# The last open wait of each compute instruction, attached to the instruction

### Which function is being tuned?

```python
Q, K, V = (split_heads(x @ W.T) for W in (Wq, Wk, Wv))
Q, K = rope(Q), rope(K)
probs = softmax(where(causal, Q @ K.T / 8, -inf))
x = layernorm(x + merge_heads(probs @ V) @ Wo.T)
h = gelu(x @ binarize(w1).T + b1)          # exact gelu
x = layernorm(x + h @ binarize(w2).T + b2)
# binarize(w) = mean(|w|, axis=1, keepdims) * sign(w)
```

### Which lines change?

Before an operation, the waits that are still open are collected, one per semaphore with the highest value. All but the last are issued as wait instructions, as before. The last is put on the instruction itself. Transfers (`dma`) keep their separate waits.

```diff
+    def _pending(self, waits, found):
+        for tok in waits:
+            if tok is None:
+                continue
+            if isinstance(tok, (list, tuple)) and tok and \
+                    isinstance(tok[0], (list, tuple)):
+                self._pending(tok, found)
+                continue
+            sem_name, val = tok
+            if val > max(self.last_wait[sem_name], found.get(sem_name, 0)):
+                found[sem_name] = val
+        return found
+
     def op(self, engname, emit, waits=()):
...
         if self.cur == engname:
-            self._waits(waits)
-            emit(self.eng[engname]).then_inc(self.sems[sem], 1)
+            pend = list(self._pending(waits, {}).items())
+            for sem_name, val in pend[:-1]:
+                self.eng[engname].wait_ge(self.sems[sem_name], val)
+                self.last_wait[sem_name] = val
+            inst = emit(self.eng[engname])
+            for sem_name, val in pend[-1:]:
+                inst._wait_ge(self.sems[sem_name], val)
+                self.last_wait[sem_name] = val
+            inst.then_inc(self.sems[sem], 1)
         return tok
```

### Where does the old version spend its time?

How to read it: one execution, slowest core, us unless ns; L and a number is a source line. 1 busy time by engine, 2 the same in 40 slices (tenths; PEclk the granted TensorE clock), 3 DMA queues, 4 the chain that set the end, 5 groups by cost and what they waited for, 6 DMA issues and landing times.

```text
span 3622.0 us, 33689 instructions; the slowest of 8 cores (3604.8 to 3622.0 us)
## 1 busy us (share of the span) xinstructions
PE 2531.8 (70%) x11026; PEld 1018.7 (28%) x11026; DVE 1007.3 (28%) x1392; ACT 1502.6 (41%) x2338; POOL 233.0 (6%) x375
## 2 busy tenths in 40 slices
PE   2996575777866977576858843119797797887976
PEld 1442121222213432121212212114343343433432
DVE  0664323222124653323131136210202202112022
ACT  0555273755842545363738826233213122122130
POOL 0000000000000000000000001111120110201101
PEclk9995666777877985667778765559898898998988
DMA  7100101000011110101010025343321322323212
GB/s 131 42 24 4 44 10 45 7 21 31 3 32 64 36 47 12 43 11 42 4 43 9 4 83 186 110 123 104 128 93 71 122 100 103 95 94 137 86 55 93
DMA packets 68825, 225.35 MB, mean 62 GB/s; under 512 B 12210, under 2 KB 16306, under 8 KB 67634
## 3 DMA queue, kind: packets, MB, share of 16 engines
q0 software_dynamic: 32960, 117.46, 11.0%
q1 hardware_dynamic: 35698, 105.74, 8.3%
HBM read 185.42 MB, written 41.94 MB: 63 GB/s over the span
## 4 chain that ended last, share of the span: by engine, by line
PE 53%; DVE 16%; ACT 12%; issue 10%; DMA 7%; another core or an unknown queue 1%; DVEq 1%; SPq 0%; POOL 0%; ACTq 0%; POOLq 0%
PE psA L593 7%; PE psB L896 6%; PE psA L928 6%; PE psE L896 6%; PE psB L563 5%; PE psE L563 5%; DMA RS<-xs 4%; PE psA L482 4%; PE psE L928 3%; PE psB L928 3%; ACT RB L616 3%; ACT RS L636 2%; DMA RW<-w 2%; ACT RB L327 2%; PE psA L604 2%
## 5 line engine op out<-in xcount | busy, mean ns | idle before, releaser
L616 ACT ACTIVATE RB<-psA,kn 128x512 bf16<-128x512 f32 (+3 forms) x1280 | 711.5, 626 | 296.9 <-PE psA L593 198.5
L593 PE MATMUL psA<-RQ 64*128 64x512 bf16 (+3 forms) x1280 | 371.7, 438 | 206.5 <-ACT RB L616 196.5
L482 PE MATMUL psA<-RW,RB 128*128 128x512 bf16 x512 | 186.7, 530 | 235.1 <-DVE RS L494 195.3
L896 PE MATMUL psB<-RW,RQ 128*128 128x512 bf16 x1024 | 266.2, 407 | 119.7 <-ACT RW L903 108.8
L947 DVE TENSOR_TENSOR RS<-psA,b2s 128x1024 f32<-128x1024 f32 x16 | 18.8, 1219 | 920.4 <-PE psE L928 920.4
L928 PE MATMUL psA<-RW 128*128 128x512 bf16 x1024 | 262.8, 379 | 7.4 <-ACT RW L903 7.4
L269 PE MATMUL psA<-RW,RB 128*128 128x512 bf16 x1024 | 230.6, 384 | 42.1 <-DMA RW<-woT 28.8
L563 PE MATMUL psE<-RB,RQ 128*65 128x512 bf16 (+3 forms) x640 | 241.0, 457 | 16.9 <-ACT RB L616 15.3
L896 PE MATMUL psE<-RW,RQ 128*128 128x512 bf16 x1024 | 250.1, 388 | 0.0
L563 PE MATMUL psB<-RB,RQ 128*65 128x512 bf16 (+3 forms) x640 | 239.9, 454 | 9.7 <-ACT RB L616 8.0
L593 PEld LDWEIGHTS psA<-RQ 64*128 64x128 bf16 x1280 | 88.3, 97 | 554.1 <-issue 540.3
(11 more groups left out here) (142 smaller groups left out, 2902.2 us busy)
## 6 DMA issues: line engine op xcount, KB each, us to landing
RW<-bw2s POOLq DMA_DIRECT2D x256, 256.0 KB, 2.8
RS<-xs SPq DMA_DIRECT2D x64, 512.0 KB, 3.8
x2s<-RS SPq DMA_DIRECT2D x32, 512.0 KB, 2.9
RW<-w POOLq DMA_DIRECT2D x32, 512.0 KB, 4.9
RW<-w POOLq DMA_DIRECT2D x8, 2048.0 KB, 9.6
RS<-x2s SPq DMA_DIRECT2D x16, 512.0 KB, 5.8
bw2s<-RB POOLq DMA_DIRECT2D x32, 256.0 KB, 3.5
RW<-x2s SPq DMA_DIRECT2D x16, 512.0 KB, 7.3
```

Source lines behind the costliest of these rows:

```text
L482: bank=bank: e.matmul(bank, attn_sup[:, hp * 512 + j * 128: hp * 512 + (j + 1) * 128], wo_b[:, hp * 1024 + piece * 512: hp * 1024 + (piece ...
L593: coff=coff, qw=qw: e.matmul(psA[:, sl * 512 + coff:sl * 512 + qw], k_fm[e64:e64 + 64, hp * S + k * 128:hp * S + (k + 1) * 128], q_fm[e64: ...
L616: k=k, hh=hh, qw=qw: e.activation(pt_sb2[k % 2][:, eh * 512 + coff: eh * 512 + qw], psA[:, sl * 512 + coff:sl * 512 + qw], AF.Exp, bias=mb ...
L896: e.matmul(ps[:, q0:q1], bw1T[:, dc * FF + fc * 128: dc * FF + (fc + 1) * 128], x2_fm[:, dc * SUP + q0:dc * SUP + q1], start=(dc == 0), st ...
```

### What were the times without the change?

| what | value |
|---|---|
| time, median of 3 (lowest to highest) | 3627.91 us (3623.43 to 3683.11) |
| span of the profiled execution, slowest of 8 cores | 3622.0 us |
| PE busy | 2531.8 us (70%), 11026 matmuls |
| ACT busy | 1502.6 us (41%) |
| DVE busy | 1007.3 us (28%) |
| POOL busy | 233.0 us (6%) |
| chain that ended last | PE 53%, DVE 16%, ACT 12%, issue 10%, DMA 7% |
| L593 scores: mean of one, count | 438 ns, 1280 |
| L563 P·V into psE, into psB: mean of one, count | 457 and 454 ns, 640 each |
| L616 exponential: mean of one, count | 626 ns, 1280 |
| granted TensorE clock, mean of the slowest core | 0.783 |

### What was expected?

The prediction took TensorE at its low clock to set the pace in attention, the longest stretch. 69 us from freed weight loads and 28 us from hand-overs made about 97 us: 3530 us, between 3430 and 3625.

### Faster or slower?

Run time went down by 3.3%.

The changed kernel took 3506.39 us (median of 5 runs, from 3503.7) against 3625.44 us for the kernel before (median of 5, the three above and two more): a ratio of 0.967, 95% interval 0.9656 to 0.9684, 119 us less.

A forecast was written before the change was run, and what follows sets the result against it.

The forecast's parts named there:

- its largest term: Attention, P·V and scores: attached waits let weight loads run ahead, 0.18 us a step, 384 low-clock steps, 69 us.
- its smallest: Projection, statistics, weight preparation, normalisation: about 700 hand-overs between engines, each some 0.04 us shorter, 28 us.
- a wait of its own in front: Attention step: each of the two P·V and two score matmuls has a separate wait, mostly long satisfied.
- the prediction's floor under a step: Attention: a step can't go much under ACT's 1.26 us for two exponentials and its hand-over.
- The feed-forward keeps its time: Feed-forward stage: it has few waits, so its time was to stay the same.
- The feared other side: Denser attention makes ACT the limit, PE idles, more low clock: near 3680 us; slower by over 2% given 0.05.

### Why the total came out close and its largest term was wrong

**The main cause.** A separate wait instruction that is still open when its engine reaches it adds 0.06 to 0.09 us to the hand-over, after the awaited event: the engine passes the wait first and only then comes to the operation (in one hand-over of the trace before, PE ended at 301.19 us, DVE's wait instruction lasted from 301.23 to 301.25, and the operation began at 301.30). An attached wait takes this away. From the end of one operation to the start of the one that waits for it the traces show 0.11 us before and 0.04 after (PE to DVE), 0.094 and 0.036 (DVE to ACT), 0.146 and 0.057 (DVE to PE). The rotations on DVE start every 0.46 us instead of 0.53. Divided by 0.07 us, the 119 us are some 1700 hand-overs on the path, as an estimate. Two runs that add nearly the same number of wait instructions show that it is the place that counts: 5911 waits added to the changed kernel where they never block cost next to nothing (3513 us against 3506), 5810 waits added to the kernel before, right behind its own open ones, cost about 160 us (ratio 1.044, 1.029 to 1.060).

The Trainium skill, page "Perfetto Trace Analysis", section "Per-instruction lifecycle: what the profiler-reported window actually captures", says that an operation of VectorE or ScalarE is pushed into a queue and waits there for its semaphores. Of a sequencer-only instruction the Trainium skill says in the same section that the sequencer itself waits, and only afterwards fetches and decodes the next one. That section does not name wait instructions among these; if they are of this kind, the traces agree, with 0.11 us from PE to DVE by way of a wait instruction and 0.04 without.

**The direction and the sum** (97 us forecast, 119 measured) were right, but the sum was made of the wrong term: the 69 us of its largest term were not there, and the 28 us of its smallest should have been nearly all. That the total came close was luck.

**The step that failed: weight loads freed from waits.** The prediction compared P·V (two in 1.00 us at the low clock, so 0.50 each) with a series of matmuls that have no waits (0.42 us each), put the 0.08 us between them down to a wait that keeps the weight load from running ahead, and came to 0.18 us a step, 69 us in all. It was nothing. The plain step took 1.534 us before and 1.534 after at the low clock, 1.156 and 1.160 at full clock, and P·V still took 0.99 us for two. Attached on TensorE alone, the waits brought 37 us, not most of the gain, and none in the plain step.

The trace of before held the answer. Timeline, the series without waits (L669) and the weight loads of one pair of P·V:

```profile
319.51 1.91 PE L669 MATMUL psE<-RS,onesr 1*64 1x512 bf16 x4
...
900.15 0.19 PEld L563 LDWEIGHTS psE<-RB,RQ 128*65 128x65 bf16 x2 [0.43 <-issue]
```

Both loads of the pair were over at 900.34 us, and its second matmul began at 900.58: the load had run 0.40 us ahead, separate wait and all. From the first P·V to the second it was 0.43 us, the same as in the series without waits. The 1.00 us are 0.43 and then 0.56 to 0.57 us from the second P·V to the scores, and the medians over 88 plain steps at the low clock are the same before and after (0.431 and 0.564 us). Halving the pair had put the cost of this change of matmul on P·V. What it consists of was not tried; the waits are not it.

Nor did each of the four matmuls of a step have a wait of its own in front, as the prediction took it. The helper leaves out a wait on what is known to have been reached; in the plain steps the second score matmul and the second P·V have one, the first of each none. In the changed kernel 1336 of the 2560 score and P·V matmuls carry a wait.

The waits also moved to a place that gives a weight load no freedom. In the view of waits of the changed kernel it is the weight load of the scores that waits for the exponential:

```profile
PEld psA L613 <- issue: 264.5, 528, 0.8
PEld psA L613 <- ACT RB L636: 239.1, 294, 3.8
```

(Columns: us in total, times, longest us.) Before the change the first line had 540.3 us and the second did not exist. A load whose wait is open still waits.

**The term that was right in kind and too small: hand-overs.** The prediction gave them 28 us, as 700 hand-overs of 0.04 us outside attention. A hand-over was worth 0.06 to 0.09 us, and most of them were not outside attention: the two attention stages gave 70 of the 127 us saved between the first matmul and the end. They lie at the seams, where PE and ACT wait for each other in turn. A step on the diagonal (with the causal mask, 256 columns) went from 1.144 to 1.010 us at full clock, by 0.075 us with the waits of PE alone attached, by 0.060 with those of ACT alone. A pair of heads with sixteen key blocks went from 25.17 us (863.19 to 888.36 us in the trace before, from its first score matmul to that of the next pair) to 24.31 us (838.22 to 862.53 in the trace after). The plain step has such hand-overs too, but one engine fills it and nothing waits on them: PE at the low clock (ACT's idle time fell from 0.27 to 0.16 us without effect), ACT at full clock, where its exponentials begin 0.57 us apart, each before the one ahead has ended. So the prediction's floor under a step, 1.26 us for two exponentials, was no floor either.

**"The feed-forward keeps its time"** was wrong: it lost 19.3 us, at the same number of matmuls. With VectorE's waits alone attached it lost 8.6 us, with ScalarE's 7.3, with TensorE's 2.1. That points to hand-overs again, around the layernorm and the change of groups; which of them it was has not been shown.

**The feared other side**, more idle time of PE and more of the run at the low clock, did not come. The mean granted clock rose from 0.783 to 0.797 on the slowest cores profiled. That it rose is a by-product: PE's busy time, which a higher clock would shorten, fell by only 13.8 of the 119 us.

### What carries over to other kernels?

Count hand-overs on the path, not instructions: a wait that is still open when the engine comes to it costs here 0.06 to 0.09 us more as an instruction of its own than attached, and a wait that is already met costs nothing unless it stands behind an open one. So look for it where engines wait for one another in turn (short dependent chains, masked steps, normalisations, seams between stages), and expect nothing in a step that one engine fills. The change attaches the wait that stands last in the list, not the one that is met last: one of VectorE's casts in attention kept a separate open wait and 0.10 us of hand-over 56 of 64 times, where the other 8 took 0.03; putting the latest wait last was not tried. And before a difference between two operations is put down to a wait, find the same operation with and without it, or run it, and look in the trace where the weight load stands.

### What did the runs show of the hardware?

A chain of dependent operations on one engine pays as well, 0.53 against 0.46 us a link in VectorE's rotations. With VectorE's waits alone attached the two projection stages, where these chains lie, became 17.1 us shorter (7.8 and 9.3), of 24.1 with all waits attached.

Wait instructions in a row are not equally dear: the second, already met, came 0.055 us after the first on ACT, 0.069 on DVE and 0.106 on PE. With every last open wait issued twice the plain step of attention at full clock grew from 1.156 to 1.186 us, although two of its four matmuls have no wait; why was not taken apart.
